# TensorE reports its routed work through its own sequencer instead of from the matmuls

## The chip, the cores and the metric

One Trainium2 chip (trn2); the kernel runs on one of its cores. The metric is the time of one execution in microseconds (us) of device time. PE stands for TensorE (the matmul engine), PEld for its weight loads, DVE for VectorE, ACT for ScalarE, POOL for GpSimd and SP for SyncE. Each engine has a sequencer that works through the engine's program in order; PEldq or PEq in a row is the sequencer of TensorE, ACTq that of ScalarE.

## What is computed

A block with causal attention and a routed feed-forward part on 4 x 1024 tokens of 128 features, in float32:

```python
x = x + attention(layernorm(x), w_q, w_k, w_v, w_o)     # causal, scores over 1024 features
h = layernorm(x)
scores = softmax(h @ gate_w.T)                          # 8 experts
top_scores, sel = top_k(scores, 2)                      # 2 experts for each token
# token rows sorted by expert: x_sorted, scores_sorted
y = (silu(x_sorted @ w1[e]) * (x_sorted @ w3[e])) @ w2[e]   # 128 -> 256 -> 128
x = x + scatter_add(y * scores_sorted)
```

## The kernel before, in words

The program is written by hand: one instruction list for each engine, with semaphores between them. There are two parts. The attention part works through 32 token tiles of 128 tokens; while it runs, GpSimd already scatters normalized token rows into one stretch of DRAM for each expert (`expert_rows`). The routed part then works through NT = 72 tiles of 128 rows that belong to one expert each (`t` = 0 to 71). The change touches the routed part alone.

A routed tile `t` passes through these steps.

- `turn_x` (line 635): TensorE transposes the 128 x 128 tile of rows that SP has loaded; one matmul. VectorE copies the product out as `xT` (`out_x`, line 1063; it waits for `xT_mm` at line 1066).
- `up` (line 642): four float32 matmuls with w1 and w3 of the expert (two records each in the trace, so eight). They wait for `xT_rdy` and, at line 646, for `Wt_rdy`: ScalarE has staged the weights (line 776). ScalarE then makes `sil` (line 781, it waits for `h_mm` at line 780), and VectorE makes `g` (line 1075).
- `down` (line 652): two matmuls with w2 (four records). They wait for `g_rdy` (line 654) and `y_rdy` (line 656, the bank is free). VectorE weighs the product into `ysb` (line 1082, waits for `y_mm` at line 1081), and GpSimd stores it by an indirect DMA (line 460) behind a wait of its own (line 457).

TensorE's order is written out in `step` (line 678). Step `t` issues `up(t)`, then `turn_x(t + 4)` (LEAD = 4), then `down(t - 3)` (LAG = 3). The tiles go in nine rows of LANES = 8: m = 0 and m = 1 are unrolled, m = 2, 3 and m = 4 to 7 are two run-time loops (`Fori`, lines 722 and 727), and m = 8 is unrolled. At each row's head `weights_of` (line 671, its load at line 673) fetches twelve expert offsets from SBUF into TensorE's registers. In the run-time loops every count that is waited for, and every weight address, is worked out from `m` by register instructions of the sequencer. In the unrolled rows the counts are constants.

Before the change the last matmul of each of the three steps carries the signal itself, for instance

```python
i.then_inc(h_mm, 1)     # line 650; xT_mm on the transpose at line 640, y_mm at line 669
```

VectorE's order in the routed part is `tile_step` (line 1085): `out_x`, `gated`, `weighted`. In the row m = 1 and the first steps of m = 2 it also works out the second half of the tile list (`list_rest`, line 1040), which TensorE waits for at line 726 before the second loop. ScalarE has run-time loops of its own (lines 822 and 828) with a load of registers at each row's head (line 770).

Of the kernel before, what the change touches and what calls it, by code (L numbers as in the profile page):

```python
# [22 lines left out]
P = 128  # L23
B, S, D = 4, 1024, 128
# [19 lines left out]
LANES = 8  # L44
OUT_LANES = 2 * LANES
MOST_TILES = (K * N_TOK + E * (P - 1)) // P
NT = -(-MOST_TILES // LANES) * LANES
# [23 lines left out]
LEAD, LAG = 4, 3  # L71
# [23 lines left out]
def build(nc, x, w_q, w_k, w_v, w_o, gate_w, w1, w2, w3, out):  # L95
# [9 lines left out]
    with ctx:  # L105
        def sb(name, shape, dt=f32):
            return ctx.enter_context(nc.sbuf_tensor(name, shape, dt))
# [4 lines left out]
        def sem(name):  # L112
            return ctx.enter_context(nc.semaphore(name))
# [12 lines left out]
        identf, identb = sb("identf", [P, P]), sb("identb", [P, P], bf16)  # L126
# [50 lines left out]
        xt = sb("xt", [P, LANES, ROW])  # L177
# [10 lines left out]
        bank = [pS[0][:, 0:512], pS[0][:, 512:], pS[1][:, 0:512], pS[1][:, 512:], *pT, pM, pO]  # L188
# [20 lines left out]
        esum_rdy, einv_rdy, row_rdy = sem("esum_rdy"), sem("einv_rdy"), sem("row_rdy")  # L209
        scattered = [sem(f"scattered{gr}") for gr in range(NG)]  # L210
        held = sem("held")
        listing, list_rdy, pad0_rdy, padded = sem("listing"), sem("list_rdy"), sem("pad0_rdy"), sem("padded")
        xt_in = [sem(f"xt_in{j}") for j in range(LANES)]
        y_out = [sem(f"y_out{q}") for q in range(OUT_LANES)]
        xT_mm, xT_rdy, h_mm, sil_rdy, g_rdy = sem("xT_mm"), sem("xT_rdy"), sem("h_mm"), sem("sil_rdy"), sem("g_rdy")
        ycol_rdy = sem("ycol_rdy")
        Wt_rdy, y_mm, y_rdy = sem("Wt_rdy"), sem("y_mm"), sem("y_rdy")
# [8 lines left out]
        def is_tile(u):  # L226
            return 0 <= u < N_TILES
# [17 lines left out]
        def group_at(s, lag):  # L245

            return next((gr for gr, (a, n) in enumerate(GROUPS) if a + n - 1 + lag == s), None)

        def wait(eng, semaphore, count):
            if count > 0:  # L250
                eng.wait_ge(semaphore, count)

        def has_xx(s):
            return is_tile(s + XT_LEAD)

        def has_tl(s):
            return is_tile(s + TV_LEAD)
# [20 lines left out]
        def turned(t):  # L278

            return range(min(2 * t + 2, t + LEAD), min(2 * t + 4, t + LEAD + 1, NT))  # L280

        def product_bank(m, j):

            return pO if isinstance(m, int) and m == 0 and j < 2 else bank[6 + j % 2]
# [4 lines left out]
        def _(sp):  # L289
# [25 lines left out]
            def load(m, pads=(), between=False):  # L315
                _, firsts = nc.values_load_multi_w_load_instructions(
                    row0[0:1, ds(m * LANES, LANES)], engines=[sp.engine], min_val=0, max_val=XS_ROWS - P,
                    skip_runtime_bounds_check_because=IN_RANGE)
                for j, r in enumerate(firsts):
                    if not isinstance(m, int) or m >= 1:  # L320
                        sp.wait_ge(ycol_rdy, m * LANES + j - LANES + 1)
                    sp.dma_start(xt[:, j, :], xs[ds(r, P), :]).then_inc(xt_in[j], 16)
                    for e in range(j, len(pads), LANES):
                        sp.dma_start(xs[ds(pads[e], P), :], padrows[:, e, :]).then_inc(padded, 16)
                    if between:
                        after_load(m * LANES + j)
# [186 lines left out]
        def _(pe):  # L513
# [12 lines left out]
            def transposes(s):  # L526

                if xx_apart(s):

                    wait(pe, xx_ev, n_xx(s - 2))  # L530
                else:
                    mixed_read(s)
                to = xx_bank(s)
                u = s + XT_LEAD
                pe.wait_ge(xn_rdy, u + 1)
                nc.tensor.transpose(to[:, 0:P], xn[:, u % 4, :], identf[:, :]).then_inc(xx_mm, 1)
# [12 lines left out]
            def projections(s):  # L549

                if xx_apart(s):
                    pe.wait_ge(xx_ev, n_xx(s))
                    mixed_read(s)
                else:
                    pe.wait_ge(xx_ev, n_xx(s))
                    if not has_xx(s):
                        mixed_read(s)
                u = s + TV_LEAD
                mm(pM[:, 0:P], A_sb[:, :], XX[:, u, :], start=True, stop=True)  # L559
                mm(pM[:, P:P + VG + E], XX[:, u, :], M_sb[:, :], start=True, stop=True).then_inc(tl_mm, 1)  # L560
# [12 lines left out]
            def ranks(gr):  # L573

                a, n = GROUPS[gr]
                pe.wait_ge(chosen_rdy, gr + 1)
                wait(pe, seen_rdy, gr)
                pe.wait_ge(xg_rdy, n_tl(a + n - 1 + RANK_LAG))
                R_ = pM[:, 0:n * E].rearrange("p (a e) -> p a e", a=n)
                if gr in LEVELS:  # L580

                    pe.wait_ge(seen_rdy, gr + 1)
                    mm(pM[:, n * E:(n + 1) * E], onesb[:, :], seen[:, gr + 1, :], start=True, stop=True)
                mm(R_, onesb[:, :], seen[:, gr:gr + 1, :].to_broadcast([P, n, E]), start=True, stop=False)
                for b in range(n - 1):
                    mm(R_[:, b + 1:, :], onesb[:, :], chosen[:, a + b:a + b + 1, :].to_broadcast([P, n - 1 - b, E]),
                       start=False, stop=False)
                mm(R_, before[:, :], chosen[:, a:a + n, :], start=False, stop=True).then_inc(rank_mm, 1)
# [24 lines left out]
            for c in range(FC):  # L613
                if c == FC // 2:
                    pe.wait_ge(woT_hi_rdy, 1)
                i = mm(pS[1][:, 0:P], wv_sb[:, c, :], woT[:, c, :], start=c == 0, stop=c == FC - 1)
# [3 lines left out]
            for c in range(FC):  # L620
# [5 lines left out]
                i = mm(pS[0][:, 0:P], wq_sb[:, c, :], wk_sb[:, c, :], start=c == 0, stop=c == FC - 1)  # L626
# [8 lines left out]
            def turn_x(m, j):  # L635

                pe.wait_ge(xt_in[j], 16 * (m + 1))
                if not isinstance(m, int) or m * LANES + j >= 2:
                    pe.wait_ge(xT_rdy, m * LANES + j - 1)
                nc.tensor.transpose(bank[j % 2][:, 0:P], xt[:, j, 0:D], identf[:, :]).then_inc(xT_mm, 1)  # L640

            def up(m, j):

                t = m * LANES + j
                pe.wait_ge(xT_rdy, t + 1)
                pe.wait_ge(Wt_rdy, t + 1)
                for c in range(2 * H // P):
                    i = mm(bank[2 + j % RING][:, c * P:(c + 1) * P], Wt[:, j % RING, c * P:(c + 1) * P],  # L648
                           xT[:, j % RING, :], start=True, stop=True)
                i.then_inc(h_mm, 1)  # L650

            def down(m, j, w):
                t = m * LANES + j
                pe.wait_ge(g_rdy, t + 1)
                if not isinstance(m, int) or m > 0:
                    pe.wait_ge(y_rdy, t - 1)
                else:

                    wait(pe, y_rdy, min(t, max(1, t - 1)))
                    if t == 2:  # L660
                        pe.wait_ge(place_rdy, NG)
                    if t == 0:
                        pe.wait_ge(x1_rdy, N_TILES)

                for c in range(H // P):
                    i = mm(product_bank(m, j)[:, 0:D], g[:, j % RING, c * P:(c + 1) * P],  # L666
                           w2_sb[:, ds(w + c * D, D)],
                           start=c == 0, stop=c == H // P - 1)
                i.then_inc(y_mm, 1)

            def weights_of(m):

# [5 lines left out]
            def step(m, j, w):  # L678

                static, t = isinstance(m, int), m * LANES + j  # L680
                m_is_0 = static and m == 0
                up(m, j)
                if m_is_0 and has_xx(N_TILES + j):
                    transposes(N_TILES + j)
                if m_is_0:
                    for v in turned(t):
                        turn_x(*divmod(v, LANES))
                elif not static or t + LEAD < NT:
                    turn_x(m + (j + LEAD) // LANES, (j + LEAD) % LANES)
                if not static or t >= LAG:  # L690
                    down(m + (j - LAG) // LANES, (j - LAG) % LANES, w[LIST0 + j - LAG])
                if m_is_0 and has_tl(N_TILES + j):
                    projections(N_TILES + j)
                if m_is_0 and group_at(N_TILES + j, RANK_LAG) is not None:
                    ranks(group_at(N_TILES + j, RANK_LAG))
# [15 lines left out]
            w = weights_of(0)  # L711
            weigh(N_TILES - 1)
            pe.wait_ge(w_in, 48)
            turn_x(0, 0)
            turn_x(0, 1)
            for j in range(LANES):
                step(0, j, w)
            pe.wait_ge(place_rdy, NG)
# [12 lines left out]
            w = weights_of(M_TILES - 1)  # L731
            for j in range(LANES):
                step(M_TILES - 1, j, w)
            for j in range(LANES - LAG, LANES):
                down(M_TILES - 1, j, w[LIST0 + j])


        @block.scalar
# [497 lines left out]
```

## Time and profile before

| | us |
|---|---|
| median of three runs | 266.28 (265.43 to 267.78) |
| the profiled execution | 268.45 |
| its span, first to last instruction | 266.6 |
| mean granted TensorE clock in it | 0.964 of full speed |

Stretches and starts below count from the start of that span; what lies around the span is 1.85 us. The routed part takes the span from about 135 us on, and its last matmuls end at about 250.7 us. The busy time of TensorE in a profile comes from modelled ends of its matmuls, which overlap: a matmul record lasts some 0.27 us, and the next one can start 0.11 us after it. So the pace is read from starts.

### The profile page before, as it was taken

To read this page: it belongs to the slowest core of one execution; us is meant where nothing else is said; L and a number is where in the kernel's file an instruction comes from. 1 tells how busy PE (TensorE), PEld (TensorE's weight loads), DVE (VectorE), ACT (ScalarE), POOL (GpSimd) and SP (SyncE) were. 2 spreads that over 40 slices of the span, in tenths; PEclk is the share of its full clock that TensorE was granted. 3 is DMA by queue.
4 is the path that set the end of the run, shared out by engine and by line. 5 is a ranking of instruction groups with operands and counts; after the bars stand their busy time and mean duration, and the time that the engine had idled before them with its cause. 6 is when DMAs were issued, how large, how long until landed. Compare 5 with 4: busy or idle time off the path is not lost.

```text
span 266.6 us, 6367 instructions
## 1 busy us (share of the span) xinstructions
PE 233.2 (87%) x1769; PEld 206.5 (77%) x1770; DVE 194.1 (73%) x893; ACT 138.1 (52%) x369; POOL 167.6 (63%) x214
## 2 busy tenths in 40 slices
PE   7979999999968889899985997999999999999500
PEld 6956787778946568586874996999999999999400
DVE  2378999877669799976768589866576666898702
ACT  2246765646534645464667373547475564755100
POOL 5433268784686888476366777777665757577710
PEclk9999999999997999999999999899999999999955
DMA  7999001110010111042033334434333334951963
GB/s 209 320 331 308 20 24 42 41 43 20 22 44 30 41 46 41 30 105 61 10 78 78 98 97 112 122 105 118 99 85 81 100 87 146 304 173 53 315 189 118
DMA packets 31211, 28.96 MB, mean 109 GB/s; under 512 B 4169, under 2 KB 25681, under 8 KB 31185
## 3 DMA queue, kind: packets, MB, share of 16 engines
q1 hardware_dynamic: 25216, 18.80, 26.0%
q0 software_dynamic: 4352, 9.05, 9.8%
q10 hardware_dynamic: 1616, 0.79, 1.0%
q8 instruction: 12, 0.20, 0.3%
q14 instruction: 15, 0.11, 0.2%
HBM read 16.40 MB, written 12.22 MB: 107 GB/s over the span
## 4 chain that ended last, share of the span: by engine, by line
PE 61%; DVE 14%; POOL 6%; ACT 6%; issue 5%; DMA 4%; ACTq 2%; POOLq 1%; SPq 0%
PE scores L648 9%; PE weighed L595 9%; PE scores L546 9%; PE turned L648 9%; PE weighed L666 5%; PE mixed L666 4%; PE turned L569 4%; POOL expert_rows L451 4%; PE mixed L559 3%; PE mixed L560 2%; DVE g L1075 2%; PE scores L640 2%; DMA choice_rows<-ysb,ycol 2%; DVE X L1192 2%; DVE ysb L1082 2%
## 5 line engine op out<-in xcount | busy, mean ns | idle before, releaser
L460 POOL DMA_INDIRECT choice_rows<-ysb,ycol x72 | 70.1, 973 | 29.3 <-issue 16.4
L451 POOL DMA_INDIRECT expert_rows<-rows,slots x64 | 64.2, 1004 | 27.6 <-issue 13.7
L776 ACT ACTIVATE Wt<-W 128x512 f32 x72 | 44.6, 624 | 15.8 <-issue 15.8
L595 PE MATMUL weighed<-TL,PT 128*128 128x136 f32 x288 | 39.9, 284 | 2.7 <-DVE X L886 1.5
L648 PE MATMUL scores<-xT,Wt 128*128 128x128 f32 x288 | 39.7, 282 | 1.4 <-issue 1.0
L595 PEld LDWEIGHTS weighed<-TL,PT 128*128 128x128 f32 x288 | 35.8, 191 | 3.8 <-issue 2.3
L546 PE MATMUL scores<-XX,TL 128*128 128x512 f32 (+3 forms) x96 | 37.5, 500 | 1.0 <-ACT TL L749 1.0
L648 PE MATMUL turned<-xT,Wt 128*128 128x128 f32 x288 | 38.1, 275 | 0.0
L648 PEld LDWEIGHTS scores<-xT,Wt 128*128 128x128 f32 x288 | 36.2, 197 | 2.1 <-issue 1.2
L648 PEld LDWEIGHTS turned<-xT,Wt 128*128 128x128 f32 x288 | 35.0, 192 | 0.0
L1067 DVE COPY xT<-scores 128x128 f32<-128x128 f32 x72 | 20.7, 289 | 17.7 <-PE scores L640 17.3
L402 POOL TENSOR_TENSOR rstd<-ve,halves 128x1 f32<-128x1 f32 x32 | 19.1, 596 | 19.9 <-DVE ve L899 19.3
L749 ACT ACTIVATE TL<-mixed 128x264 f32<-128x264 f32 x32 | 12.5, 391 | 36.8 <-PE mixed L560 36.8
L765 ACT ACTIVATE Pr<-scores,negmax 128x128 f32<-128x128 f32 (+7 forms) x32 | 23.9, 747 | 8.4 <-DVE negmax L874 8.2
L874 DVE TENSOR_REDUCE negmax<-scores 128x1 f32<-128x128 f32 (+7 forms) x32 | 23.6, 738 | 5.8 <-PE scores L547 5.8
L666 PE MATMUL weighed<-w_sb,g 128*128 x148 | 23.3, 281 | 0.9 <-DVE ysb L1082 0.9
L546 PEld LDWEIGHTS scores<-XX,TL 128*128 128x128 f32 x96 | 16.1, 194 | 9.8 <-issue 7.6
L759 ACT ACTIVATE PT<-turned 128x512 f32<-128x512 f32 (+3 forms) x48 | 21.9, 491 | 2.7 <-PE turned L569 2.7
L666 PE MATMUL mixed<-w_sb,g 128*128 x140 | 21.6, 277 | 0.9 <-DVE ysb L1082 0.9
L781 ACT ACTIVATE sil<-turned 128x256 f32<-128x256 f32 x36 | 13.8, 384 | 16.2 <-PE turned L648 16.1
L781 ACT ACTIVATE sil<-scores 128x256 f32<-128x256 f32 x36 | 13.6, 379 | 15.6 <-PE scores L648 14.5
L1075 DVE TENSOR_TENSOR g<-sil,scores 128x256 f32<-128x256 f32 x36 | 15.1, 419 | 8.6 <-ACT sil L781 8.6
(144 smaller groups left out, 444.4 us busy)
## 6 DMA issues: line engine op xcount, KB each, us to landing
xt<-expert_rows SPq DMA_DIRECT2D x72, 66.0 KB, 1.9
XX<-choice_rows SPq DMA_DIRECT2D x16, 256.0 KB, 3.6
W<-L_ffn_w SPq DMA_DIRECT2D x2, 1024.0 KB, 9.5
choice_rows<-ysb,ycol POOLq DMA_INDIRECT x72, 2.3
X<-L_attn_in_features SPq DMA_DIRECT2D x2, 512.0 KB, 7.7
expert_rows<-rows,slots POOLq DMA_INDIRECT x64, 2.4
out<-X SPq DMA_DIRECT2D x4, 256.0 KB, 5.1
expert_rows<-padrows SPq DMA_DIRECT2D x1, 528.0 KB
```

The lines of the kernel that those rows point to most:

```text
L451: nc.gpsimd.indirect_dma_start(xs, bass.IndirectOffsetOnAxis(ap=slots[:, u, k:k + 1], axis=0), rows[:, u % ROWS_RING, k, :], None).then_in ...
L460: nc.gpsimd.indirect_dma_start(yb, bass.IndirectOffsetOnAxis(ap=ycol[:, q, 0:1].bitcast(u32), axis=0), ysb[:, q, :], None).then_inc(y_out[ ...
L546: mm(pS[u % 2][:, c:c + n * P], TL[:, u, 0:P], keys, start=True, stop=c + 512 < w)
L595: i = mm(pO[:, 0:VG], PT[:, u % 2, kt * P:(kt + 1) * P], TL[:, keys_of(u)[0] + PAIR * kt, P:], start=kt == 0, stop=kt == blocks(u) - 1)
L648: i = mm(bank[2 + j % RING][:, c * P:(c + 1) * P], Wt[:, j % RING, c * P:(c + 1) * P], xT[:, j % RING, :], start=True, stop=True)
L666: i = mm(product_bank(m, j)[:, 0:D], g[:, j % RING, c * P:(c + 1) * P], w2_sb[:, ds(w + c * D, D)], start=c == 0, stop=c == H // P - 1)
L759: copy(PT[:, u % 2, 4 * c * P:4 * c * P + w], pT[n % 2][:, 0:w], ACT.Copy).then_inc(pt_ev, 1)
L765: copy(Pr[:, u % 2, 0:w], pS[u % 2][:, 0:w], ACT.Exp, bias=negmax[:, u:u + 1], scale=1.0, accum_out=rowsum[:, u:u + 1]).then_inc(p_rdy, 1)
L776: copy(Wt[:, j % RING, :], W[:, ds(w * (SET // WIDE), SET)], ACT.Copy).then_inc(Wt_rdy, 1)
L781: copy(sil[:, j % RING, :], bank[2 + j % RING][:, 0:H], ACT.Silu).then_inc(sil_rdy, 1)
L874: v.tensor_reduce(negmax[:, u:u + 1], pS[u % 2][:, 0:blocks(u) * P], AX.X, ALU.max, negate=True).then_inc(max_rdy, 1)
L1067: v.tensor_copy(xT[:, j % RING, :], bank[j % 2][:, 0:P]).then_inc(xT_rdy, 1)
```

## The change

The three last matmuls signal three new semaphores, which only TensorE itself waits for. A new function `tell` waits on TensorE until such a semaphore has its count and then lets TensorE's sequencer increment the semaphore that VectorE and ScalarE wait for, as before. In a step, `y_mm` of the step before is told right behind `up(t)`; `h_mm` of `up(t)` and then `xT_mm` of `turn_x(t + 4)` are told behind `down(t - 3)`, at the end of the step. No wait of VectorE, ScalarE, GpSimd or SP is changed.

```diff
+        turned_pe, up_pe, down_pe = sem("turned_pe"), sem("up_pe"), sem("down_pe")
...
-                nc.tensor.transpose(bank[j % 2][:, 0:P], xt[:, j, 0:D], identf[:, :]).then_inc(xT_mm, 1)
+                nc.tensor.transpose(bank[j % 2][:, 0:P], xt[:, j, 0:D], identf[:, :]).then_inc(turned_pe, 1)
...
-                i.then_inc(h_mm, 1)
+                i.then_inc(up_pe, 1)
...
-                i.then_inc(y_mm, 1)
+                i.then_inc(down_pe, 1)
+
+            def tell(done, count, signal):
+
+                pe.wait_ge(done, count)
+                pe.sem_inc(signal, 1)
...
                 up(m, j)
+                if not static or t > LAG:
+                    tell(down_pe, t - LAG, y_mm)
                 if m_is_0 and has_xx(N_TILES + j):
...
                 if not static or t >= LAG:
                     down(m + (j - LAG) // LANES, (j - LAG) % LANES, w[LIST0 + j - LAG])
+                tell(up_pe, t + 1, h_mm)
+                if m_is_0:
+                    for v in turned(t):
+                        tell(turned_pe, v + 1, xT_mm)
+                elif not static or t + LEAD < NT:
+                    tell(turned_pe, t + LEAD + 1, xT_mm)
...
-            turn_x(0, 0)
-            turn_x(0, 1)
+            for j in range(2):
+                turn_x(0, j)
+                tell(turned_pe, j + 1, xT_mm)
...
+            tell(down_pe, NT - LAG, y_mm)
             for j in range(LANES - LAG, LANES):
                 down(M_TILES - 1, j, w[LIST0 + j])
+                tell(down_pe, NT - LANES + j + 1, y_mm)
```

## Rows read from the trace of the kernel before

**Rows 1.** The page: busy time by engine, and the chain by engine.

```profile
PE 233.2 (87%) x1769; PEld 206.5 (77%) x1770; DVE 194.1 (73%) x893; ACT 138.1 (52%) x369; POOL 167.6 (63%) x214
...
PE 61%; DVE 14%; POOL 6%; ACT 6%; issue 5%; DMA 4%; ACTq 2%; POOLq 1%; SPq 0%
```

**Rows 2.** Windows: stretch, length, busy PE, PEld, DVE, ACT, POOL; then PEclk, DMA.

```profile
139.40:142.60 3.20, 0.46 (x5) 0.24 (x5) 2.99 (x18) 1.67 (x2) 2.10 (x3) 1.00 0.31 85
142.60:146.20 3.60, 2.78 (x28) 2.54 (x27) 3.04 (x21) 3.33 (x7) 2.33 (x3) 1.00 0.37 83
153.90:163.40 9.50, 8.98 (x78) 8.46 (x76) 9.19 (x36) 6.13 (x14) 7.06 (x9) 1.00 0.34 93
163.00:165.10 2.10, 0.71 (x4) 0.55 (x5) 2.10 (x7) 0.15 (x1) 1.52 (x2) 1.00 0.45 105
165.40:168.70 3.30, 3.30 (x18) 3.30 (x17) 2.97 (x11) 1.08 (x3) 2.38 (x4) 0.50 0.46 135
...
224.00:236.00 12.00, 12.00 (x109) 11.95 (x108) 9.71 (x37) 7.29 (x17) 7.63 (x8) 1.00 0.97 291
```

**Rows 3.** Timeline of PE, two up groups in a row: start, length, what.

```profile
196.10 1.06 PE L648 MATMUL scores<-xT,Wt 128*128 128x128 f32 x8
...
197.55 1.06 PE L648 MATMUL scores<-xT,Wt 128*128 128x128 f32 x8
```

**Rows 4.** Timeline: a transpose on PE and the copy that waits for it.

```profile
183.81 0.27 PE L640 MATMUL scores<-identf,xt 128*128 128x128 f32 x1
...
184.12 0.29 DVE L1067 COPY xT<-scores 128x128 f32<-128x128 f32 x1 [0.46 <-PE scores L640]
```

**Rows 5.** Lines of PE's sequencer, loop 722: count, ns (min/median/max), first and last start.

```profile
L722 PEldq ALU_OP  x1: 32/32/32, 176.6 to 176.6; - x1
...
L673 PEldq TENSOR_LOAD <-wcol x1: 930/930/930, 177.3 to 177.3; - x1
...
L645 PEldq ALU_OP  x2: 32/34/36, 178.3 to 179.2; - x2
...
L646 PEldq EVENT_SEMAPHORE  x1: 51/51/51, 178.4 to 178.4; - x1
...
L656 PEldq ALU_OP  x1: 32/32/32, 178.8 to 178.8; - x1
...
L666 PEldq FUSED_REGOPS  x2: 37/44/51, 178.9 to 179.0; - x2
```

**Rows 6.** Timeline of PE at the same row's head.

```profile
176.95 1.06 PE L648 MATMUL turned<-xT,Wt 128*128 128x128 f32 x8
...
178.49 1.13 PE L648 MATMUL scores<-xT,Wt 128*128 128x128 f32 x8
```

**Rows 7.** Timeline of PE where the first loop is entered.

```profile
163.36 0.71 PE L666 MATMUL mixed<-w_sb,g 128*128 x4 [0.45 <-DVE ysb L1082]
165.10 1.80 PE L648 MATMUL scores<-xT,Wt 128*128 128x128 f32 x8 [1.04 <-issue]
...
167.76 1.55 PE L648 MATMUL scores<-xT,Wt 128*128 128x128 f32 x8
...
169.70 0.50 PE L648 MATMUL turned<-xT,Wt 128*128 128x128 f32 x3
```

**Rows 8.** GpSimd's line 459, an increment behind a wait, all 32 stores.

```profile
L459 POOLq EVENT_SEMAPHORE  x32: 17/17/17, 196.9 to 242.5; - x32
```

**Rows 9.** Timeline of ACT and DVE where ScalarE's first loop is entered.

```profile
152.95 0.63 ACT L776 ACTIVATE Wt<-W 128x512 f32 x1 [1.78 <-issue]
...
153.88 0.42 DVE L1075 TENSOR_TENSOR g<-sil,scores 128x256 f32<-128x256 f32 x1 [1.17 <-ACT sil L781]
```

**Rows 10.** Line 727 of PE's sequencer, where the last row begins.

```profile
L727 PEldq ALU_OP  x1: 32/32/32, 236.0 to 236.0; - x1
```

**Rows 11.** PE's timeline at the same place.

```profile
236.38 0.27 PE L640 MATMUL scores<-identf,xt 128*128 128x128 f32 x1
...
237.22 1.02 PE L648 MATMUL scores<-xT,Wt 128*128 128x128 f32 x7
```

## The prediction

> **What bounds the kernel now.** I read the page first: TensorE is busy 87% of the span and holds 61% of the chain that ended last, far ahead of VectorE's 14% [rows 1]. Then the windows by stage, since the change sits in the routed part alone. From about 170 to 236 us every window that I asked for is full on TensorE, as the one that stands here: 12.00 of 12.00 [rows 2]. Then its timeline: one up group starts 1.45 after the other [rows 3]. A step has 13 matmul records (8 up, 1 turn, 4 down), so one takes 1.45/13 = 0.1115. That is the pace of records back to back: a record that carries a signal is followed as closely as any other. So the signals that the change takes off cost TensorE nothing that it could give back, and anything that holds TensorE between two records from there on is paid in full.
>
> In one stretch TensorE is not the bound. From 153.9 to 163.4 VectorE is busy 9.19 of 9.50 [rows 2]: it works out the second tile list, and TensorE waits for it (0.45 before 163.36) [rows 7].
>
> The decisive view is the last one, the lines of TensorE's sequencer [rows 5] beside the timeline of its array [rows 6]. At 176.6 the sequencer already runs the loop's end (line 722), when the last up group of that row has not begun (176.95). So it has issued a whole step ahead of the array. It spends that lead on the row's head: from line 722 at 176.6 over the load of registers (0.93) to the first up at 178.49 go 1.9 us, and the array loses only 0.09 of it (176.95 + 1.45 = 178.40) and some 0.07 in a longer first group (1.13 against 1.06). Where there is no lead, the same head is laid bare: with the down at 163.36 held by VectorE, the next up comes only at 165.10, after 1.04 of "issue" [rows 7]. This row also shows that a wait of the sequencer holds all that stands behind it, even register work that needs nothing.
>
> **The change, part by part.** What it removes: three signals on matmuls in each of 72 tiles. Worth nothing, as above.
>
> What it adds: three waits with an increment per tile, on the sequencer. I take each as one instruction, because GpSimd's wait and increment at lines 457 and 459 appear as one event with 32 records for 32 stores [rows 8]. One sequencer instruction follows the other by about 0.11: from 178.3 (line 645) over 178.4, 178.8, 178.9 and 179.0 to 179.2 (line 645 again), eight in all [rows 5]. In the run-time loops a count not yet in a register needs a register instruction before its wait, as at line 645. That holds for the count of the turn (t + 5), which nothing has computed earlier; t + 1 is there from line 646.
>
> The lead goes: the sequencer can't pass the last wait of a step before `turn_x` of that step has ended, and by then only `down`'s four records, 0.45, are left in front of the array. Counted from the start U of an up group: its last record starts at 0.78, the turn at 0.89. A signal is seen 0.31 after its matmul's start (184.12 against 183.81, 0.04 after the modelled end) [rows 4]. So up's wait passes at 1.09, the register instruction runs at 1.20, the turn's wait at 1.31 (its signal came at 1.20), line 646 at 1.42. From line 646 to the first up matmul go 0.09, and 0.07 for the longer first group [rows 5, 6]: 1.58, where 1.45 was needed. Two steps in eight have one more register instruction (line 645), 0.03 on average. A step loses about 0.15. The other wait, for `down` behind `up`, costs nothing: that `down` ends as `up` begins, and the up group (0.89) covers the wait and the six or seven instructions up to `down`; without that cover it would be 0.11. Without the register instruction the loss is 0.04, the low end; with a wait and an increment of 0.11 each it is 0.37, the high end. I take 0.15, the nearest rows being TensorE's own.
>
> What is queued behind: the next up, so the array. For VectorE and ScalarE the signals come some 0.1 to 0.2 later. That falls on work needed three or four steps later (LEAD, LAG), so I count nothing; without that distance it would be the same 0.1 to 0.2 a step, on top.
>
> The sum, by stretch:
> - Run-time loops, 48 tiles: 47 passages, less 5 at a row's head and 3 in VectorE's stretch, so 39 x 0.15 = 5.9.
> - Heads 2, 4, 5, 6 to the next row (backward jumps): the turn's wait at 1.31, line 722 at 1.42, the up 1.89 + 0.07 later, 3.38, less 1.45, less the 0.16 already paid: 1.77. Four of them: 7.1.
> - Heads without a jump back, 3 to 4 and 7 to 8: line 727 at 236.0 to the up at 237.22 [rows 10, 11] and 0.07 is 1.29; 1.42 + 1.29 - 1.45 = 1.26. At 7 to 8 the kernel already loses 237.22 - 236.38 - 0.56 = 0.28 and 0.07; so 0.91 + 1.26 = 2.2.
> - Head 1 to 2: already bare [rows 7]; two more instructions, 0.2.
> - Head 0 to 1 and the row m = 1: nothing. ScalarE holds its first weights until 152.95 for its own row's head, VectorE's next product waits for that (1.17) [rows 9], and from there VectorE is the bound until 163.4 [rows 2]. Without this cover it would be 1.0 and 8 x 0.05.
> - Unrolled rows 0 and 8, constants and no register instruction: 16 x 0.05 = 0.8.
> - Tail: the last stores go through GpSimd's queue; nothing, at most four instructions, 0.4.
>
> Sum: 5.9 + 7.1 + 2.2 + 0.2 + 0.8 = 16.2. The profiled execution took 268.45, so 284.65; on the median of 266.28 that is 282.5. The ends: with 0.04 a step and 1.3 a head, about +9; with 0.37 a step (39 x 0.37 + 16 x 0.2) and 2.0 a head, about +30.
>
> One page prices the wait otherwise than the row. The trace has the signal seen by VectorE 0.04 after the modelled end [rows 4]. The Trainium skill (Advanced Engine Details and Errata, section Miscellaneous Facts) gives 50 to 100 ns for a sequencer's reading of a semaphore on TRN2. As an estimate from that page, up's wait would pass 0.01 to 0.06 later, which makes up to 55 x 0.06 + 6 x 0.06 = 3.7 more, 286.2 in place of 282.5. No row of TensorE's own waits tells the two apart, so I keep the row.
>
> **The rivals.**
> - No wait holds anything (not slower): the new waits travel with the matmuls to the array, as the waits on weight loads do, and the sequencer keeps its lead. It decides at the row's heads: line 722 would still run before the row's last up group starts. Then 266.3. The half clock from 165.4 to 168.7 [rows 2] may then fall elsewhere or nowhere; it costs 169.70 - 165.10 = 4.60 for two steps of 1.45, so 1.7 [rows 7], and 264.6 at best. For it: matmuls do wait without holding the sequencer. Against it: the bare head at 165.10. The Trainium skill (Perfetto Trace Analysis, section Per-engine timelines) has an instruction that the sequencer alone handles wait in the sequencer, and a matmul in a wait queue behind it; by that rule the trace's 1.04 of issue agrees and this rival falls.
> - The clock: each bare head is followed by a stretch at half clock, as the one at 165.4 is: five more drops (heads 2 to 6) at 1.7, 8.5 more, 291. For it: 163.0 to 165.1 has 0.71 busy of 2.10, and the drop follows. Against it: 139.40 to 142.60 has 0.46 of 3.20, and the clock stays at 1.00, through the next window too [rows 2]; a laid bare head would idle for 1.9, between full steps.
> - Heavier reports: a wait and its increment are two instructions, on TensorE too: 0.37 a step, 39 x 0.22 + 16 x 0.15 = 11 more, 293.5.
> - Lighter ones: the row's heads stay hidden in part, since the load of registers starts before the last wait, or the register instruction is not on the path: +8, 274.
>
> **How the numbers follow.** My forecast, 282.5 with its own range of 276 to 290, gets 0.72; heavier reports 0.10; the clock 0.07; lighter 0.06; no wait holds 0.05. The range for 8 in 10 reaches to the lighter and just to the heavier case: 274 to 294. A measurement of this kernel tells about 1% from no change, 2.7 us. Only the case in which no wait holds lies inside or below that: 0.04 within 1%, 0.01 faster (its best is 264.6, 0.6% off); so 0.95 slower.
>
> **What would show it.** In the profile after: the up groups of the run-time loops 1.55 to 1.65 apart instead of 1.45, with the first record of each group late; line 722 or 727 behind the turn's wait, after the row's last up group has started, and some 3.2 to 3.4 us between two up groups across a row's head with "issue" before the second; new events of TensorE's sequencer, three a tile; busy TensorE below 12.00 of 12 in every window from 170 us on; VectorE and ScalarE with more idle time that TensorE ends. Wrong would be: steps still 1.45 apart, heads still hidden, or a half clock behind most heads.

## The result and the profile after

The kernel with the change takes 287.42 us (286.47 to 288.67, ten runs); the kernel before took 266.50 beside it. The ratio is 1.0785, with a 95% interval of 1.0755 to 1.0814: 20.9 us slower. The forecast was 282.5 with a range of 274 to 294. The profiled execution took 287.03, its span 285.2; against the one of before that is 18.6 more, since that one lay 2.0 above its median and this one 0.4 below its own.

The page of the kernel after (busy time by engine, granted clock in 40 slices, the chain by engine, two of the costliest groups) answers to [rows 1]:

```profile
PE 244.9 (86%) x1769; PEld 209.9 (74%) x1770; DVE 194.6 (68%) x893; ACT 139.7 (49%) x369; POOL 167.9 (59%) x214
...
PEclk9999999999979999999979999999999999999975
...
PEld 30%; PE 29%; issue 11%; DVE 7%; POOL 6%; PEldq 5%; ACT 5%; DMA 4%; SPq 1%; POOLq 0%
...
L1084 DVE COPY xT<-scores 128x128 f32<-128x128 f32 x72 | 20.9, 291 | 39.4 <-PEq L675 38.7
```

The same matmuls stand there (x1769), and the other engines' busy time hardly moves. What grows in the chain is "issue" (5% to 11%), and TensorE's sequencer (PEldq) now has a share of its own. VectorE's copy waits 38.7 us for line 675, the new increment.

Windows of the kernel after, with the columns of [rows 2]:

```profile
142.00:145.50 3.50, 3.27 (x20) 3.30 (x21) 2.89 (x18) 3.03 (x6) 2.23 (x3) 0.51 0.39 99
...
207.00:222.00 15.00, 13.41 (x107) 12.19 (x106) 7.69 (x32) 7.33 (x17) 7.66 (x8) 1.00 0.26 71
```

TensorE was full in the run-time loops; now 1.6 of 15.00 are idle, and the modelled ends hide most of the rest. The pace shows in its timeline, at the end of one row and the start of the next (before: [rows 3, 6]):

```profile
192.22 1.13 PE L649 MATMUL turned<-xT,Wt 128*128 128x128 f32 x8
193.19 0.27 PE L641 MATMUL scores<-identf,xt 128*128 128x128 f32 x1
193.29 0.61 PE L667 MATMUL weighed<-w_sb,g 128*128 x4
193.89 1.13 PE L649 MATMUL turned<-xT,Wt 128*128 128x128 f32 x8
...
197.07 1.13 PE L649 MATMUL scores<-xT,Wt 128*128 128x128 f32 x8 [1.50 <-issue]
```

One up group follows the other by 193.89 - 192.22 = 1.67 where it was 1.45, and across the row's head by 3.18. "issue" before the up group says that the array waited for nothing but its own sequencer. Lines of that sequencer in one step (stretch 221.0 to 222.9) and at the head just shown, with the columns of [rows 5]:

```profile
L675 PEldq EVENT_SEMAPHORE  x3: 51/51/51, 221.9 to 222.4; - x3
...
L674 PEldq ALU_OP  x1: 32/32/32, 222.0 to 222.0; - x1
...
L647 PEldq EVENT_SEMAPHORE  x1: 51/51/51, 222.2 to 222.2; - x1
...
L742 PEldq MOVE  x1: 34/34/34, 195.7 to 195.7; - x1
...
L679 PEldq TENSOR_LOAD <-wcol x1: 887/887/887, 195.9 to 195.9; - x1
```

Three events a tile, each of them wait and increment in one. The second loop is set up at 195.7, long after the row's last up group has begun (193.89). Before the change the same line of the program (then 727) ran at 188.7, just as that row's last up group began, and at the head before that one the sequencer was ahead of the group [rows 5, 6]. From the trace of before:

```profile
L727 PEldq MOVE  x1: 29/29/29, 188.7 to 188.7; - x1
...
188.71 1.06 PE L648 MATMUL turned<-xT,Wt 128*128 128x128 f32 x8
```

By rows, from the starts of the up groups (loss = after less before):

| part | predicted | measured |
|---|---|---|
| rows 3 to 7, 35 steps inside the rows | 5.25 | 8.1 |
| heads 3 to 4, up to 7 to 8 | 7.48 | 7.9 |
| row m = 2 with the head behind it | 2.37 | 1.77 |
| rows 0 and 1 with the heads behind them | 0.6 | 2.33 |
| row 8 | 0.4 | 0.74 |
| sum | 16.1 | 20.8 |

What is left to the span's 18.6: the attention part is 0.5 and the tail behind the last up group 1.7 shorter, in these two executions; nothing here says why. Row 2 shows little only because the kernel before paid its half clock there [rows 2, 7]: without those 1.7 its loss is 3.5.

### The profile page after: what moved, and what is told of

Same layout as the page of the kernel before. It is cut to its first block, busy times and chain, and to the rows that moved or that the text cites. A ratio compares the mean times of both kernels' runs of the same rounds, so it can differ in the third digit from the quotient of the medians.

```text
span 285.2 us, 6637 instructions
## 1 busy us (share of the span) xinstructions
PE 244.9 (86%) x1769; PEld 209.9 (74%) x1770; DVE 194.6 (68%) x893; ACT 139.7 (49%) x369; POOL 167.9 (59%) x214
## 4 chain that ended last, share of the span: by engine, by line
PEld 30%; PE 29%; issue 11%; DVE 7%; POOL 6%; PEldq 5%; ACT 5%; DMA 4%; SPq 1%; POOLq 0%
PEld scores L649 10%; PEld turned L649 10%; PE weighed L596 9%; PE scores L547 8%; PEld weighed L667 4%; PEld mixed L667 4%; PE turned L570 4%; POOL expert_rows L452 4%; PE mixed L560 3%; PEldq L679 2%; PE mixed L561 2%; DMA TL<-L_attn_w_v 2%; PEld scores L641 2%; ACT TL L766 1%; DMA choice_rows<-ysb,ycol 1%
## 5 line engine op out<-in xcount | busy, mean ns | idle before, releaser
L649 PE MATMUL scores<-xT,Wt 128*128 128x128 f32 x288 | 40.7, 284 | 12.2 <-issue 9.9
L1084 DVE COPY xT<-scores 128x128 f32<-128x128 f32 x72 | 20.9, 291 | 39.4 <-PEq L675 38.7
L649 PEld LDWEIGHTS scores<-xT,Wt 128*128 128x128 f32 x288 | 35.0, 192 | 17.0 <-issue 12.0
L649 PE MATMUL turned<-xT,Wt 128*128 128x128 f32 x288 | 41.6, 288 | 0.4 <-PE scores L641 0.4
L649 PEld LDWEIGHTS turned<-xT,Wt 128*128 128x128 f32 x288 | 35.7, 195 | 4.6 <-issue 0.8
L570 PE MATMUL turned<-identf,Pr 128*128 128x128 f32 x144 | 21.3, 275 | 0.0
```

What stands on the lines that cost most here:

```text
L570: i = nc.tensor.transpose(pT[n % 2][:, kt % 4 * P:(kt % 4 + 1) * P], Pr[:, u % 2, kt * P:(kt + 1) * P], identf[:, :])
```

## Experiments

The theory: the sequencer of TensorE used to run a step ahead of the array. A report at the end of a step ends that lead, so the row's heads (1.6 to 1.9 us of sequencer work) lie bare; and inside a row it costs what the chain of sequencer instructions from the last up record to the next up group exceeds 1.45. Rivals: it is the number of added instructions, wherever they stand; or VectorE and ScalarE get their signals too late; or the clock. "Up report", "turn report" and "down report" are the three calls of `tell` in a step. The diffs are against the changed kernel; ratios and losses are against the kernel before, which took 266.15 beside runs 1 to 4, 267.27 beside runs 5 to 8 and 266.39 beside run 9.

**1. Only the down report is left.**

```diff
-                i.then_inc(up_pe, 1)
+                i.then_inc(h_mm, 1)
...
-                tell(up_pe, t + 1, h_mm)
...
-                    tell(turned_pe, t + LEAD + 1, xT_mm)
```

> Only the report of the down products goes through TensorE's sequencer (behind the next up group); the up and turn signals sit on their matmuls as before. Theory (the sequencer's lead and its path at the end of a step): the wait lies under an up group of 0.89, so steps in the loops stay 1.45; the sequencer can't be a step ahead any more, so each row's head is laid bare by 1.0 to 1.3; six heads, 272 to 274 us. Rival (each report has its own share, in every step): a third of the 20.9 us, 273.5, but with steps of about 1.52 and heads little changed. Rival (the later signals cost, not TensorE's waiting): y later by 0.1 only, 266.5.

Measured: 271.09, ratio 1.0182 (1.0107 to 1.0256), +4.9, just below the range. TensorE's timeline at the head before the second loop:

```profile
200.31 1.06 PE L649 MATMUL turned<-xT,Wt 128*128 128x128 f32 x8
202.82 1.13 PE L649 MATMUL scores<-xT,Wt 128*128 128x128 f32 x8 [0.90 <-issue]
```

The steps are 1.45 again; only the heads lose, those of the loops take 2.43 to 2.74 each. The report lies under the up group. The sequencer still gets to the row's end while that step's matmuls run, but not a step ahead: here the loop's line (735) runs at 201.1, 0.8 after the row's last up group began, where before the change it ran 0.35 ahead of it [rows 5, 6]. So about 1.0 of the head is bare.

**2. Only the reports at the step's end are left.**

```diff
-                i.then_inc(down_pe, 1)
+                i.then_inc(y_mm, 1)
...
-                if not static or t > LAG:
-                    tell(down_pe, t - LAG, y_mm)
```

> The counterpart: only the up and turn reports at the end of a step go through the sequencer; the down product signals from its matmul. Theory: steps of 1.67 and heads of 3.1 as in the changed kernel, nearly the whole loss, 285 to 288 us. Rival (own shares): two thirds, 280.5, steps of 1.60. Together with the run above the theory wants the two losses to add up to clearly more than 20.9 (26 to 28), the rival to 20.9.

Measured: 288.79, ratio 1.0826 (1.0747 to 1.0904), not told apart from the whole change; steps 1.67, the heads of the loops 3.15 to 3.41. TensorE's timeline, two up groups inside a row:

```profile
201.37 1.13 PE L649 MATMUL turned<-xT,Wt 128*128 128x128 f32 x8
...
203.04 1.13 PE L649 MATMUL turned<-xT,Wt 128*128 128x128 f32 x8
```

So the down report is worth 4.9 alone and nothing beside the others. The losses don't add (4.9 + 22.6 is 27.5, the whole is 20.9), as waits in one chain don't, and as instructions that each have a price would.

**3. The waits without the increments.** The matmuls signal `h_mm`, `xT_mm` and `y_mm` directly, and TensorE waits for the same counts at the same places.

```diff
-                i.then_inc(up_pe, 1)
+                i.then_inc(h_mm, 1)
...
-                pe.wait_ge(done, count)
-                pe.sem_inc(signal, 1)
+                pe.wait_ge(signal, count)
```

> The matmuls signal VectorE and ScalarE directly, as before; TensorE's sequencer waits at the same three places for those same signals but increments nothing. Theory: the waiting is the loss, and an event without an increment is 0.045 shorter, two of them on the path: steps 1.58 in the loops, heads 3.05, 281 to 283 us. Rival (what costs is that VectorE and ScalarE hear late, through the sequencer): as before, 266.5.

Measured: 273.13, ratio 1.0253 (1.018 to 1.0325), +7.0, far less than I had thought the waits alone to cost. The timeline at a head:

```profile
201.16 1.06 PE L649 MATMUL turned<-xT,Wt 128*128 128x128 f32 x8
...
203.97 1.13 PE L649 MATMUL scores<-xT,Wt 128*128 128x128 f32 x8 [1.20 <-issue]
```

The sequencer's lines in two of its steps (199.0 to 201.0):

```profile
L674 PEldq ALU_OP  x2: 32/32/32, 199.4 to 200.8; - x2
...
L647 PEldq EVENT_SEMAPHORE  x2: 51/51/51, 199.5 to 200.9; - x2
```

The heads of the loops are bare (2.75 to 2.90), the steps are 1.45 (the first two of a row 1.52 and 1.48). There is no event for these waits. By the semaphores that the trace's records name, the wait for `up` rides in the loops on the register instruction of line 674. The wait for the turn rides inside a loop row on the first weight load of the next up group (199.6 and 201.1 here), where it doesn't hold the sequencer; at a loop row's end it rides on the loop's own line (736 or 741), where it does. In the unrolled rows it is mostly the other way round: the wait for `up` travels with a weight load, and the one for the turn rides on the event of line 647, which was there already. A wait without an increment got no instruction of its own; only together with an increment it became an event. So the lost lead is shown apart from the reports: waiting alone lays the heads bare. For the steps this run is no clean half of the change, since inside a row mostly only one of the two waits at the step's end holds the sequencer.

**4. The instructions without the waiting.** The matmuls signal directly; `tell` waits for a count that is already met and increments a semaphore that nobody reads. The calls ahead of the loop and in the tail are left out.

```diff
-                pe.wait_ge(done, count)
-                pe.sem_inc(signal, 1)
+                pe.wait_ge(g_rdy, count)
+                pe.sem_inc(done, 1)
...
-                tell(up_pe, t + 1, h_mm)
+                tell(up_pe, t - LAG + 1, h_mm) if not static or t >= LAG else None
```

> The matmuls signal directly, and TensorE's sequencer has the same three events a tile with an increment each (of semaphores that nobody reads), but waits for counts that have long been reached. Theory: 1.3 us of sequencer work a step fits under 1.45, so steps stay 1.45; the lead grows by only 0.1 to 0.15 a step after each head, about 1.0 of the 1.9 that a head takes, so the heads are laid bare by 0.5 to 1.0 each: 270 to 273 us. Rival (only the waiting counts): 266.5. Rival (the number of instructions counts, whatever they wait for): as the changed kernel, 285 to 288.

Measured: 267.93, ratio 1.006 (1.002 to 1.0101), below the range. Its profiled execution, 271.67, was the longest of its ten and has stretches at half clock up to 172 us, so only what comes later is read from it. TensorE's timeline across a head:

```profile
202.71 1.06 PE L649 MATMUL turned<-xT,Wt 128*128 128x128 f32 x8
...
204.30 1.13 PE L649 MATMUL scores<-xT,Wt 128*128 128x128 f32 x8
...
205.87 1.13 PE L649 MATMUL scores<-xT,Wt 128*128 128x128 f32 x8
...
207.39 1.06 PE L649 MATMUL turned<-xT,Wt 128*128 128x128 f32 x8
```

The events are there:

```profile
L675 PEldq EVENT_SEMAPHORE  x202: 51/51/51, 144.3 to 250.4; - x101
```

The steps are 1.45; the head, 1.59 to 1.86, and the two steps behind it lose about 0.3 together. The instructions alone are worth 1.8 of the 20.9, the waits alone 7.0 (run 3). The remaining 12 need both: instructions that stand behind a wait for the array.

**5 and 6. One more event, at the end of the step or behind the down report.** It waits for a count met long ago and increments a semaphore that nobody reads.

```diff
                     tell(turned_pe, t + LEAD + 1, xT_mm)
+                pe.wait_ge(w_in, 48)
+                pe.sem_inc(spare, 1)
```

```diff
                     tell(down_pe, t - LAG, y_mm)
+                pe.wait_ge(w_in, 48)
+                pe.sem_inc(spare, 1)
```

> The changed kernel with one more event per step of TensorE's sequencer (a wait that is long met, and an increment that nobody reads) at the very end of each step, behind the turn's report. Theory (the end of a step is a path of sequencer instructions, 0.15 for an event with an increment): steps 1.82 in the loops, 1.73 in the unrolled rows, heads 0.15 longer too; 9 to 11 us more than the changed kernel, 296 to 299. Rival (the waits for the array set the pace, not the events behind them): nothing, 287.4.

> The same extra event, placed behind the down report, where an up group of 0.89 runs on the array. Theory: the sequencer has some 0.3 to spare there before it waits for up's end, so the same instruction costs nothing: 287.4, 286.5 to 288.5. Rival (every sequencer instruction costs wherever it stands): as the run above, 296 to 299.

Measured: at the end 297.07 (1.1125, 1.1066 to 1.1183); behind the down report 287.17 (1.0751, 1.0696 to 1.0806), no more than the change itself. Timeline of the first, two up groups in a row:

```profile
210.26 1.13 PE L650 MATMUL scores<-xT,Wt 128*128 128x128 f32 x8
...
212.08 1.13 PE L650 MATMUL turned<-xT,Wt 128*128 128x128 f32 x8
```

and of the second:

```profile
185.65 1.13 PE L650 MATMUL turned<-xT,Wt 128*128 128x128 f32 x8
...
187.32 1.13 PE L650 MATMUL turned<-xT,Wt 128*128 128x128 f32 x8
```

1.82 against 1.67, and 1.58 becomes 1.73 in the unrolled rows: one event with an increment on the path is 0.15, and the same event under the up group is nothing. The two runs differ by 9.9, which is 0.15 in 66 of the 72 steps.

**7. The up and turn reports of a step moved behind the next up group.**

```diff
                 up(m, j)
+                if not static or t > 0:
+                    tell(up_pe, t, h_mm)
...
+                    tell(turned_pe, t + LEAD, xT_mm)
...
-                tell(up_pe, t + 1, h_mm)
...
-                    tell(turned_pe, t + LEAD + 1, xT_mm)
```

> All three reports stand behind the next up group (up and turn of the step before, then down), the same number of events and increments. Theory: no wait at the end of a step any more, the path lies under the up group: steps 1.45, heads 2.4 to 2.6 as in the run with the down report alone; 271 to 274 us. Rival (signals that come late cost: here up and turn are told about 0.4 later than in the changed kernel): slower than 287.4. Rival (the number of events with an increment): 287.4.

Measured: 278.84, ratio 1.0427 (1.036 to 1.0493): the number is missed by some 5, and the runs lie apart (277.89 to 280.68). TensorE's timeline, in row 0, then in a loop:

```profile
144.48 1.06 PE L649 MATMUL scores<-xT,Wt 128*128 128x128 f32 x8
...
148.13 1.22 PE L667 MATMUL weighed<-w_sb,g 128*128 x4 [2.49 <-DVE ysb L1101]
149.14 1.91 PE L649 MATMUL scores<-xT,Wt 128*128 128x128 f32 x8
...
192.07 1.06 PE L649 MATMUL turned<-xT,Wt 128*128 128x128 f32 x8
...
193.52 1.06 PE L649 MATMUL turned<-xT,Wt 128*128 128x128 f32 x8
...
195.93 1.13 PE L649 MATMUL scores<-xT,Wt 128*128 128x128 f32 x8 [0.79 <-issue]
```

In the loops it does as expected: steps 1.45, heads 2.41 to 2.54. What was missed are reports that are held up. Inside a row they pass no later than in the changed kernel: in the step that begins at 192.07 the up report passes at 193.17, 0.32 after the last up record began. But the reports of a row's last step stand behind the head: the up report of the step that begins at 193.52 passes at 195.95, 1.3 later than that. In rows 3 to 7 the step behind the head takes 1.73 to 1.76 (run 1: 1.52) and the third step 1.51 to 1.89 (run 1: 1.45). In row 0 the third tile's reports stand behind an up group that comes only after attention work, and the up report passes 3.2 later than it could. A later `down` then waits 2.49 for VectorE, and the up group at 149.14 starts 4.66 after the one before, where before the change it was 2.58; the next takes 2.56 for 1.45, partly at half clock (0.65 from 149.0 to 152.5). From the first up group to the first of row 2 it is 3.9 more than before.

**8. Only the up report is left.**

```diff
-                nc.tensor.transpose(bank[j % 2][:, 0:P], xt[:, j, 0:D], identf[:, :]).then_inc(turned_pe, 1)
+                nc.tensor.transpose(bank[j % 2][:, 0:P], xt[:, j, 0:D], identf[:, :]).then_inc(xT_mm, 1)
...
-                    tell(turned_pe, t + LEAD + 1, xT_mm)
...
-                    tell(down_pe, t - LAG, y_mm)
```

> At the end of a step only the up report stays with the sequencer; turn and down signal from their matmuls. Theory: up's signal is there at 1.10 after the up group's start, one event of 0.15 and the next step's wait follow by 1.33, just in time for the 1.34 at which the next weight load is due: steps 1.45, heads bare (2.8 to 3.0): 273 to 276 us. So the loss of the run with both reports (22.6) sits in the second event and the register instruction of the pair, not in one half of it. Rival (own shares): half of 22.6, 277.5, with steps of 1.56.

Measured: 276.41, ratio 1.0344 (1.029 to 1.0398), just above the range; the rival's 277.5 is as near, so the steps decide. Its timeline:

```profile
192.05 1.13 PE L649 MATMUL scores<-xT,Wt 128*128 128x128 f32 x8 [1.22 <-issue]
193.57 1.13 PE L649 MATMUL scores<-xT,Wt 128*128 128x128 f32 x8
195.09 1.06 PE L649 MATMUL turned<-xT,Wt 128*128 128x128 f32 x8
196.54 1.06 PE L649 MATMUL turned<-xT,Wt 128*128 128x128 f32 x8
```

Steps 1.45 (1.52 at the two ends of a row) and not 1.56, heads 2.90 to 3.02. One report at the step's end costs the heads and nothing inside a row: its chain comes to 1.43, just under 1.45 (below). The turn report behind it is what lengthens the step.

**9. Row 0 without reports.** Its matmuls signal directly; the other rows report, with counts less 8.

```diff
-                i.then_inc(up_pe, 1)
+                i.then_inc(h_mm if direct(m) else up_pe, 1)
...
-                tell(up_pe, t + 1, h_mm)
+                if not static or t >= DIRECT:
+                    tell(up_pe, t + 1 - DIRECT, h_mm)
```

> The changed kernel, but the tiles of row 0 (t = 0 to 7) signal from their matmuls as before; rows 1 to 8 report through the sequencer. Open is why the changed kernel loses about 2.3 us up to the first loop where I had counted 0.6. Theory: in row 0 VectorE and ScalarE still finish the attention part and the wait for their products is what ends last, so signals told late by TensorE's sequencer there are paid, and the head from row 0 to 1 is bare (2.56): with row 0 direct it is again 15.0 us long and its head hidden, while row 1 stays partly covered by VectorE; 284.5 to 286 us. Rival (what rows 0 and 1 lose is swallowed by VectorE's list work before the first loop, and the difference lies in the loops): no change, 287.4.

Measured: 286.03, ratio 1.0762 (1.0719 to 1.0805); the interval doesn't part it from the whole change. From the first up group to the first of row 2 it takes 30.66, after the change 31.33, before it 28.99: row 0's own reports are worth some 0.7 there. The rest stays. Row 0 takes 16.2 and not the 15.0 that I expected, with its head still bare (2.47), since that row's last steps report turns of row 1 and the load of registers comes behind them (the bracket names VectorE, whose copy had ended 0.8 before):

```profile
149.28 1.13 PE L655 MATMUL turned<-xT,Wt 128*128 128x128 f32 x8
151.75 1.13 PE L655 MATMUL scores<-xT,Wt 128*128 128x128 f32 x8 [0.79 <-DVE xT L1091]
...
202.61 1.13 PE L655 MATMUL scores<-xT,Wt 128*128 128x128 f32 x8
204.19 1.13 PE L655 MATMUL scores<-xT,Wt 128*128 128x128 f32 x8
```

The last two lines show what I hadn't planned. In two steps of each loop row the counts less 8 stand in registers already, no register instruction runs between the two events, and the step is 1.58 instead of 1.67: 0.09 for that one instruction.

## Why the prediction was right, and where its sizes were off

**The removed signals** are not removed: each of the three matmuls still signals, only to a semaphore of TensorE's own, so no run shows what a matmul without a signal would take. That a signal costs nothing is right all the same by the trace of before: from 196 to 236 us a record behind a signalling one starts 0.111 after it, a record behind any other 0.112 (medians).

**The lost lead** is right. Loop line and register load now come after the last report; waiting alone does it (third run). The heads with a jump back, forecast at 1.77 each, lost 1.78, 1.72, 1.70 and 1.65. That they agree so well is luck, three errors nearly cancel: the way from the loop's line to the up group is 1.6 after the change and not 1.96 (at the head that I read, the branch began later and the load of registers took longer, 0.93 for 0.85); the reports ahead of it take longer; and the 0.16 taken off as already paid was 0.1 at one of the four heads before the change and 0.05 or nothing at the others. Head 3 to 4 was undersized, 1.26 for 1.73, because I took its price from the last row's head, whose counts are constants [rows 10, 11]; 7 to 8 lost 1.07 for 0.91.

**The step at the end of which the reports stand** is the term that was mis-sized: 0.15 forecast, 0.22 measured, and 0.13 for 0.05 in the unrolled rows. By the times in the trace's records, which the views round, in the loop step that begins at 200.51, counted from its first up record: the last up record starts at 0.855, the up report passes at 1.172, the register instruction follows at 1.321, the turn report at 1.414, the weights' event (line 647) at 1.563, the next up's weight load at 1.639, the matmul at 1.670. The wait passes 0.317 after the last up record began, as taken (0.31). What failed is "one sequencer instruction follows the other by about 0.11": that holds for events that only wait (0.11 to 0.13) and nearly for register instructions (0.09), but an event that also increments holds the next instruction for 0.15. Two of them lie on the path, which is the 0.08. Runs 5 and 6 show it by themselves. With one report the same chain is 1.172 + 0.149 + 0.076 + 0.031 = 1.43, below 1.45, and run 8 has its steps at 1.45. I read the price of GpSimd's event [rows 8] as a count of instructions, which it is, but not as a duration on TensorE. In rows 3 to 7 the term is 2.9 of the missing us.

**The down report** costs nothing beside the others, as forecast (run 2). Inside a row it is covered by the up group, as said: alone it leaves the steps at 1.45 (run 1). But the reason given was too short for the heads: alone it costs them most of 4.9, and there it is the later waits that cover it.

**Rows 0 and 1, "nothing"**, was wrong in part: 2.33 for 0.6. The cover that I named, VectorE's list, doesn't hold: from 153.9 to 163.4 VectorE is busy 7.88 of 9.50 after the change, where it was 9.19 before. It waits again for the reports, in the middle of that stretch:

```profile
154.03 0.29 DVE L1084 COPY xT<-scores 128x128 f32<-128x128 f32 x1 [0.94 <-PEq L675]
...
157.18 0.29 DVE L1084 COPY xT<-scores 128x128 f32<-128x128 f32 x1 [0.41 <-PEq L675]
```

By the starts, 0.86 of the 2.33 lie in the steps of row 0, 1.11 in the head 0 to 1 (2.56 where it took 1.45) and 0.36 in row 1, which goes at 1.58, with its head. Run 9 puts about 0.7 on row 0's own reports; how the rest divides between TensorE's sequencer and VectorE isn't settled.

**Late signals** cost nothing in the loops of the changed kernel, as counted: from 168 to 250 us every wait of TensorE's array that the view lists ends with "issue", none with VectorE or ScalarE:

```profile
PE scores L649 <- issue: 7.5, 5, 1.6
```

The 0.1 to 0.2 that the signals come late there are covered by LEAD and LAG; the 1.3 and 3.2 of run 7 were not. The first two steps of row 0, 1.82 and 1.73 after the change for 1.21 and 1.11, are no proof of late signals: with direct signals and the waits alone (run 3) they are 1.59 and 1.56.

**The rival "no wait holds"** is out: the waits hold the sequencer, since with their increments they are events of its own. A wait without one can travel with a weight load, as the rival has it (run 3). The Trainium skill (Perfetto Trace Analysis, section Per-engine timelines) has sequencer-only instructions wait in the sequencer, and the "issue" of 1.50 before the up group agrees. **"Heavier reports"** suspected the increment rightly, but wait and increment are one event of 0.15, not two instructions, and a step loses 0.22, not 0.37. **"Lighter"** is out, the heads are as bare as forecast. **The clock** is out: every window from 192 to 252 us has 1.00, with idle times of 1.5 at the heads. The half clock of before, from 165.4, is not there; one of the same length stands at 142.0 to 145.5 (0.51), where the up groups were waiting anyway: from the fourth to the seventh up group of row 0 it is 6.08 after the change and 5.56 before, so it cost 0.5 at most.

The Trainium skill (Advanced Engine Details and Errata, section Miscellaneous Facts) gives 50 to 100 ns for a sequencer's reading of a semaphore. Here TensorE's own wait passes 0.317 - 0.275 = 0.04 after the modelled end of the matmul: a little less than the page's figure, and the same as VectorE's in [rows 4]. The sum by the page, 286.2, came nearer to the result by chance, since what was longer is the event and not the passing of the wait.

## What to carry to other kernels

A signal on a matmul cost nothing here, while a wait of TensorE's sequencer for its own matmul ended the lead of that sequencer, and what the lead had hidden (a loop's head with a load of registers, 1.6 us) then stood bare. Price such a wait by following the sequencer from the record that it waits for to the next matmul, and compare that chain with the step: up to the 1.45 of a step it was free, every instruction beyond was paid in full (runs 5, 6, 8 and 9). Before you count on another engine's busy stretch to cover a delay, look whether that engine itself waits for what is delayed, as VectorE did in row 1.

## What was not expected of the hardware

- On TensorE's sequencer an event that waits and increments holds the next instruction for 0.15 us, one that only waits for 0.11 to 0.13; the same event under the up group costs nothing (run 6).
- A wait without an increment has no instruction of its own in run 3: it rides on the next register instruction, event or weight load. In the unrolled row 8 the turn's wait rides on an event that holds the sequencer, and the steps are 1.45 there as well.
- A half clock in the routed part comes at different places in the profiled executions, one of each kernel: runs 1, 3, 5 and 9 have no window below 1.00 from 132 to 200 us, the kernel before has one at 165.4, the changed one at 142.0, run 4 two. Whether the change has a part in it, and what sets it, stays open.
